# One program for everything behind the first self-attention, with the second folding spread over the second attention's last tiles and the last stage's first turns

**Profile.** How to read it: one execution, slowest core, us unless ns; L and a number is a source line. 1 busy time by engine, 2 the same in 40 slices (tenths; PEclk the granted TensorE clock), 3 DMA queues, 4 the chain that set the end, 5 groups by cost and what they waited for, 6 DMA issues and landing times. The chain is left out here.

```text
span 1059.3 us, 14179 instructions
## 1 busy us (share of the span) xinstructions
PE 991.0 (94%) x4804; PEld 612.2 (58%) x4820; DVE 609.8 (58%) x1761; ACT 535.3 (51%) x1348; POOL 208.5 (20%) x370
## 2 busy tenths in 40 slices
PE   6999999999999999986999999999976899779997
PEld 3544444444444444434876777777754476657885
DVE  2556554565545455544527888888875134526776
ACT  1555555555556555543446676676752233135552
POOL 0300000000000000020124443434421011215665
PEclk9999999999999999999999999999997899889999
DMA  9210111000012100012011101120000500010100
GB/s 322 95 36 20 36 26 36 20 19 17 21 35 80 36 20 21 20 60 80 6 46 51 51 15 56 50 70 1 1 20 1 175 20 31 30 30 30 41 31 30
DMA packets 25163, 47.40 MB, mean 45 GB/s; under 512 B 2285, under 2 KB 15748, under 8 KB 24324
## 3 DMA queue, kind: packets, MB, share of 16 engines
q1 hardware_dynamic: 25092, 46.50, 13.0%
HBM read 31.80 MB, written 14.68 MB: 44 GB/s over the span
## 5 line engine op out<-in xcount | busy, mean ns | idle before, releaser
L671 ACT ACTIVATE a_probs<-a_probs,a_negmax 128x1024 f32<-128x1024 f32 (+7 forms) x256 | 196.1, 767 | 208.2 <-DVE a_negmax L713 208.1
L713 DVE CUSTOM_DVE_ANT_0 a_probs<-a_ps_s,a_hide 128x1024 f32<-128x1024 f32 (+7 forms) x256 | 183.7, 755 | 203.8 <-PE a_ps_s L595 203.7
L595 PE MATMUL a_ps_s<-a_q_t,a_k_t 64*128 64x512 f32 (+3 forms) x768 | 158.9, 517 | 9.1 <-DVE a_negmax L713 9.1
L611 PE MATMUL a_ps_o<-a_probs,a_v_s 128*64 128x512 f32 (+3 forms) x768 | 139.6, 499 | 1.4 <-DVE a_v_s L725 1.2
L573 PE MATMUL a_ps_p<-a_xt,a_w 128*128 128x512 f32 x256 | 123.8, 617 | 8.3 <-DMA a_xt<-in_xt 7.9
L595 PEld LDWEIGHTS a_ps_s<-a_q_t,a_k_t 64*128 64x128 f32 x768 | 61.2, 185 | 82.0 <-issue 38.7
L611 PEld LDWEIGHTS a_ps_o<-a_probs,a_v_s 128*64 128x64 f32 x768 | 48.5, 137 | 84.5 <-issue 76.6
L573 PEld LDWEIGHTS a_ps_p<-a_xt,a_w 128*128 128x128 f32 x256 | 45.5, 192 | 82.2 <-issue 73.0
L152 POOL MEMSET x_vbd<- 128x6592 f32 x1 | 5.6, 5596 | 423.8 <-DVE a_v L704 423.8
L580 PEld LDWEIGHTS a_ps_p<-a_w,a_xt 128*128 128x128 f32 x512 | 60.8, 192 | 19.4 <-issue 19.4
L987 PE MATMUL t_ps_w<-k_wk,t_nt 128*128 128x390 f32 (+1 forms) x192 | 70.6, 517 | 1.4 <-ACT t_nt L1123 1.3
(11 more groups left out here) (210 smaller groups left out, 1497.1 us busy)
## 6 DMA issues: line engine op xcount, KB each, us to landing
d_heads<-a_out SPq DMA_DIRECT2D x16, 512.0 KB, 2.8
t_heads<-d_heads SPq DMA_DIRECT2D x8, 1024.0 KB, 5.5
a_w<-in_a_w SPq DMA_DIRECT2D x8, 384.0 KB, 3.9
x_wkv<-in_w_t SPq DMA_DIRECT2D x2, 1024.0 KB, 11.3
t_xb<-in_x SPq DMA_DIRECT2D x8, 256.0 KB, 5.7
d_x<-t_x SPq DMA_DIRECT2D x4, 512.0 KB, 4.9
a_xb<-d_x SPq DMA_DIRECT2D x1, 2048.0 KB, 8.5
d_x<-a_x SPq DMA_DIRECT2D x16, 128.0 KB, 1.7
```

The lines of the kernel that those rows point to most:

```text
L595: mm = pe.matmul(ps_s[:, h, lo:hi], k_t[rows, m % 2, q0:q0 + P], q_t[rows, m % 2, lo:hi], start=True, stop=True)
L611: mm = pe.matmul(ps_o[rows, lo:hi], v_s[:, j % PB, rows], probs[:, j % PB, h, lo:hi], start=j == 0, stop=last)
L671: nc.scalar.activation(probs[:, j % PB, h, kt * P:S], probs[:, j % PB, h, kt * P:S], ACT.Exp, bias=negmax[:, m % 2, j, h:h + 1], scale=-1. ...
L713: nc.vector.tensor_tensor_reduce(probs[:, j % PB, h, q0:S], ps_s[:, h, q0:S], hide[:, 0:S - q0], -1.0, 3.4e38, ALU.add, ALU.min, negmax[:, ...
```

**Old kernel.**

| what | before |
|---|---|
| median of 3 runs | 1064.64 us (1062.56 to 1066.87) |
| the profiled execution | 1061.26 us, span in the trace 1059.3 us |
| PE busy | 991.0 us (94%) |
| PEld busy | 612.2 us (58%) |
| DVE busy | 609.8 us (58%) |
| ACT busy | 535.3 us (51%) |
| POOL busy | 208.5 us (20%) |

**Task.**

```python
x = _layernorm(x + _L0_attn_ref(x, ...))    # 16 heads of 64, causal
x = _layernorm(x + _L0_xattn_ref(x, ctx_768, mask, ...))  # 16 heads, a null key
x = _layernorm(x + _L0_ffn_ref(x, w1, w2))  # quantised, 1024 hidden channels, gelu
x = _layernorm(x + _L1_attn_ref(x, ...))    # one head of 256, causal
x = _layernorm(x + _L1_xattn_ref(x, ctx_768, Wq, Wk, Wv, Wo, bo))  # 8 heads of 64
x = _layernorm(x + _L1_ffn_ref(x, W, b, ...))             # one 256 x 256 product
```

```python
# _L1_attn_ref
q = (y_all @ Wq + bq) / jnp.sqrt(dk); k = y_all @ Wk + bk; v = y_all @ Wv + bv
weights = softmax(where(causal, einsum('bid,bjd->bij', q, k), -inf))
return einsum('bij,bjd->bid', weights, v) @ Wo + bo
# _L1_xattn_ref
q = x @ Wq; k = context @ Wk; v = context @ Wv          # split into 8 heads of 64
attn = softmax(einsum('bhid,bhjd->bhij', q, k) * d ** -0.5)
return einsum('bhij,bhjd->bhid', attn, v) @ Wo + bo
```

**Patch.** One block, shared places, steps interleaved.

The four programs become one block. The attention and the folding become classes whose steps can be called one by one (`SelfAttention1`, `Folding1`), and the token stages call them at given turns. Four things move:

- The first sequence's four query projections stand in turn 17 of the first token stage (NT is 16), the first two scores in turns 18 and 19, with the matching steps on ACT and DVE.
- The second sequence's tiles run in falling width, as the first's did; before, wide and narrow ones alternated.
- The folding's 16 key and query products stand in threes of banks between the steps of tiles 12, 13 and 14 (4, 4 and 8), and its 10 value products in turn 2 of the last stage.
- The last two tiles of the attention run in turns 0 to 2 of the last stage.

The attention's and the folding's operands take the SBUF places of tensors that are no longer read, and their PSUM tiles overlap those of the token stages; waits on the earlier stage's last reads stand where the barriers stood. Loads of the folding's weights are issued once the first stage has weighed its last tile. The clearing of the folding's two operands moves to POOL, behind the first stage's turns. Most of the diff is changed indentation; its core:

```diff
-    FALLING = tuple(range(KT - 1, -1, -1))
-    MIXED = tuple(i for p in range(KT // 2) for i in (KT - 1 - p, p))
-    SEQ = [(0, i) for i in FALLING] + [(1, i) for i in MIXED]
+class SelfAttention1:
+    SEQ = [(b, i) for b in range(B) for i in range(KT - 1, -1, -1)]
...
+    def tensor(self, pe, n, between=None):
+        if 0 < n < NT - 1:
+            self.score(pe, n + 1)
+        if KT - self.NPART <= n < KT:
+            self.project(pe, n)
+        if between:
+            between()
+        self.turn(pe, n)
+        if n > 0:
+            self.weigh(pe, n - 1)
...
+    def scalar(self, act, n, between=None):
+        if 0 < n < NT - 1:
+            self.exponential(act, n + 1)
+        if KT - self.NPART <= n < KT:
+            self.take_q(act, n)
+        if between:
+            between()
+        self.turned_probs(act, n)
...
+    def vector(self, dve, n, between=None):
+        if 0 < n < NT - 1:
+            self.masked(dve, n + 1)
+        if n < NT:
+            self.inverse(dve, n)
+        if between:
+            between()
+        if n >= 2:
+            self.norm(dve, n - 2)
+        if 1 <= n <= NT:
+            self.residual(dve, n - 1)
...
+class Folding1:
+    N_KV, N_VW = 2 * NP1, 2 * NP1 + NP1 * DC
+    N = N_VW + B * len(BLK)
+    BANKS = 3
...
+        self.first = (attn.ps_s[:, 0, 512:S], attn.ps_s[:, 1, 512:S], attn.ps_t[:, 512:S])
+        self.second = (attn.ps_t[:, 0:512], attn.ps_o[:, 0], attn.ps_o[:, 1])
...
+    def tensor(self, pe, lo, hi):
+        given, attn = self.given, self.attn
+        for n in range(lo, hi):
+            i = n - self.N_VW
+            if n == 0:
+                pe.wait_ge(given.keys_in, given.keys_count)
+                pe.wait_ge(attn.maxed, NT - 4)
+                pe.wait_ge(attn.pt_out, NT - 4)
...
+            if i == 0:
+                pe.wait_ge(given.wout_in, 16)
+                pe.wait_ge(attn.pt_out, NT)
+                self.all_taken(pe, n)
+            if i in (1, 2):
+                pe.wait_ge(attn.res, NT - 2 + i)
+            if i >= self.BANKS or i < 0 and n >= self.BANKS:
+                self.taken(pe, n - self.BANKS)
...
             def turn(at, u):
+                if u == NT + 1:
+                    pe.wait_ge(pt_out, NT * NW)
+                    pe.wait_ge(xnt_out, NT)
+                    nxt.project(pe, 0)
+                    nxt.project(pe, 1)
+                if u == NT + 2:
+                    nxt.score(pe, 0)
+                if u == NT + 3:
+                    nxt.score(pe, 1)
                 at(turn_hidden, FORWARD)
...
                 at(hidden, HIDDEN)
+                if u == NT + 1:
+                    nxt.project(pe, 2)
                 at(turn_probs, SCORE)
                 at(turn_x3, FORWARD)
                 at(weigh, WEIGH)
...
+                if u == NT + 1:
+                    nxt.project(pe, 3)
                 at(values, FORWARD)

             turns(turn)
+            pe.wait_ge(res3, NT)
+            pe.wait_ge(vw_out, NT)
+            pe.wait_ge(hqt_out, NT)
+            for n in range(NT - 4):
+                nxt.tensor(pe, n)
+            for i in range(2):
+                nxt.tensor(pe, NT - 4 + i, lambda: folding.tensor(pe, i * 4, i * 4 + 4))
...
+            pool.wait_ge(o_s, NT)
+            folding.clear_operands()
+            for n in range(NT - 3):
+                nxt.rstd_of(pool, n)
...
 # the last stage, TensorE
-                def turn(at):
+            def turn(at, u):
+                if u == 0:
+                    attn.tensor(pe, NT - 2, lambda: fold.tensor(pe, 8, 12))
+                    fold.tensor(pe, 12, 16)
+                if u == 1:
+                    attn.tensor(pe, NT - 1)
+                if u == 2:
+                    attn.weigh(pe, NT - 1)
+                    fold.tensor(pe, fold.N_VW, fold.N_VW + 5)
                 at(score, SCORE)
                 at(turn_x4, 0)
+                if u == 2:
+                    fold.tensor(pe, fold.N_VW + 5, fold.N)
                 at(weigh, WEIGH)
                 at(turn_x5, FORWARD)
                 at(turn_probs, TURN)
                 at(feed_forward, FORWARD)
...
 # the last stage, VectorE
+            def turn(at, u):
+                if u == 0:
+                    attn.vector(dve, NT - 2, lambda: fold.vector(dve, 8, 12))
+                    fold.vector(dve, 12, 16)
+                if u in (1, 2):
+                    attn.vector(dve, NT - 2 + u)
+                if u == 2:
+                    fold.vector(dve, fold.N_VW, fold.N_VW + 5)
+                if u == 3:
+                    attn.norm(dve, NT - 1)
                 at(residual, LAST, YN)
                 at(soft_scores, SCORE)
                 at(norm, FORWARD, XN)
                 at(norm, LAST, YN)
+                if u == 2:
+                    fold.vector(dve, fold.N_VW + 5, fold.N)
                 at(soft_sum, SCORE)
                 at(residual, WEIGH, XN)
...
 # program
-        token_stage_0(nc, src, keep, fold_0, start, nc.sbuf_base, early_lo)
...
-        self_attention_1(nc, src, keep, fold_1.loads + fold_1.late)
-        fold_cross_attention(nc, src, keep, "x1", fold_1, NP1, CTX, False, keep.wk1, keep.vw1)
-        token_stage_1(nc, src, keep, out)
+        with nc.Block() as block:
+            attn, folding, rest = token_stage_0(nc, t, src, keep, fold_0, start, late_lo, early_lo, cross_1, block)
+            token_stage_1(nc, t, src, keep, out, rest, attn, folding, block)
```

More of the change, by code:

```diff
@@ L820, in token_stage_0 @@
         hs = early.sb("t0_hs", [P, 5, G])
+        held = early.sb("t0_held", [P, 1])
+        x3_place = early.at
+        x3 = early.sb("t0_x3", [P, G, D + 4])
         x2 = late.sb("t0_x2", [P, G, D])
@@ new lines, in _, with load, hide_keys, store @@
+        @block.sync
+        def _(sp):
+            def load(k):
+                at = k % (G // L) * L
+                if k >= G // L:
+                    sp.wait_ge(outp, (k - G // L + 1) * L)
+                    sp.wait_ge(res1, (k - G // L + 1) * L)
+                if k > 0:
+                    start.load_heads(sp, keep, k)
+                sp.dma_start(xb[:, at:at + L], src["x"][:, k * L:(k + 1) * L, :]).then_inc(x_in[k % (G // L)], 16)
+            def hide_keys():
+                last = N_KV + NP0 - 1
+                sp.wait_ge(start.hide_s, 1)
+                sp.wait_ge(by_v, count[last - 1])
+                sp.wait_ge(by_a, count[last])
+                for b in range(B):
+                    sp.dma_start(keep.wk0[P - 1:P, b, DC - 1, :].rearrange("p (h j) -> p h j", h=H0),
+                                 start.hide0[:, b:b + 1, :].broadcast_to([1, H0, J0])).then_inc(hide_in, 16)
+            def store(g):
+                sp.wait_ge(normed[X3N], g * G + G)
+                sp.dma_start(keep.x3_d[:, g * G:(g + 1) * G, :], x3[:, :, 4:D + 4]).then_inc(x3_st, 16)
+            sp.dma_start(nxt.hide[:, S - P:S], src["tri"][:, 1, :]).then_inc(nxt.hide_in, 16)
+            for k in range(NT // L):
+                load(k)
+                if k == 1:
+                    hide_keys()
+                if k >= 5 and k % 2 == 1:
+                    store((k - 5) // 2)
+            sp.wait_ge(xnt, NT)
+            sp.wait_ge(res1, NT)
+            sp.wait_ge(x3_st, 2 * 16)
+            nxt.load_tokens(sp, 0)
+            for g in range(NG - 2, NG):
+                store(g)
+            sp.wait_ge(o_s, NT)
+            for dst, of, landed in fold_1.loads + fold_1.late:
+                sp.dma_start(dst, of).then_inc(landed, 16)
+            sp.wait_ge(x2pre, NT)
+            sp.wait_ge(normed[X2N], NT)
+            sp.wait_ge(x3_st, NG * 16)
+            nxt.load_tokens(sp, 1)
+            for n in range(KT):
+                nxt.store(sp, n)
@@ new lines, in _, with null_values, take @@
+        @block.scalar
+        def _(act):
+            def null_values():
+                act.wait_ge(start.v_clear, 1)
+                act.wait_ge(given.keys_in, given.keys_count)
+                for h in range(2):
+                    rows = slice(h * DH, (h + 1) * DH)
+                    nc.scalar.copy(vbd[rows, :, :, P + h * J0:P + h * J0 + 1],
+                                   nul[rows, 1:2].rearrange("p (a b c) -> p a b c", a=1, b=1).broadcast_to([DH, NP0, B, 1]))
+            def take(lo, hi):
+                for n in range(lo, hi):
+                    if by_dve[n]:
+                        continue
+                    act.wait_ge(made, n + 1)
@@ L927, in fold @@
                     bank = banks[n % NB]
                     if n < N_KV:
-                        if n == 0:
-                            pe.wait_ge(given.keys_in, given.keys_count)
-                        if n == 1:
-                            pe.wait_ge(given.values_in, 16)
-                        at = (n % 2 * NP0 + n // 2) * P
-                        for c in range(2):
-                            mm = pe.matmul(bank[:, 0:CTXP], wkv[0:CR, c, at:at + P], ctx_t[0:CR, c, :], start=c == 0, stop=c == 1)
```

(249 more changed lines are left out.)

1636 lines of the change are left out of this document (672 added, 964 removed).

**After the run.** The kernel now needs 2.3% less time.

The kernel takes 1038.54 us (median of 4 runs, 1035.95 to 1041.44), against 1063.93 us before: a ratio of 0.9769, 95% interval 0.9747 to 0.9792, 25.4 us less. The profiled execution took 1039.72 us, its span 1037.9.

A forecast was written before the change was run, and what follows sets the result against it. TensorE was taken to bound the stretches touched, with only its holes at the stage boundaries able to pay: 14 us at the first plus net 14 at the second, 28 off 1064.6, gives 1036.5 us, range 1027 to 1049.

The forecast's parts named there:

- First boundary, forecast 14 us: End of first token stage: second attention's first projections and scores moved into its last turns, estimated to gain 14 us.
- the chains that end these turns are VectorE's and do not lengthen: First stage's last turns: reason why shorter holes take most of the moved work left by two holes' 9.4 us.
- 13.8 us of moved matmuls: First boundary: moved projections and two scores at the fast rate, 2 x 3.60 + 6.60 us, mostly absorbed by holes.
- the slow rate of the moved matmuls: First boundary: projections and scores ran alone for 16.0 us, partly slow; eight records took 6.13 us, then 3.60.
- Second boundary, forecast 14 us: Around the folding: some 17 us from idle, holes and slow matmuls, less 3 to 4 for new waits, net 14.
- the 2 us of the forecast: Last stage's first turns, 940 to 960 us: about 2 us of slow matmuls, counted as gain.
- forecast 2.6: Second boundary: the folding's first products, 6.38 us at the slow rate, take about 3.7; 2.6 us gained.
- the 3.5 us of holes: Last stage's first turns, 940 to 960 us: TensorE holes besides the load wait, 3.5 us, counted as gain.
- the new waits, forecast at 3 to 4 us: Attention's four short last tiles: softmax chain shares VectorE and ScalarE with folding's copies, in three banks; 3 to 4 us lost.
- the 9.2 us of boundary waits: Second boundary: TensorE idle of 5.45 us ahead of the folding and 3.79 us behind it goes, 9.2 us gained.

**Why the prediction was nearly right.**

The time of 1038.54 us lies 2 us above the predicted 1036.5 and inside 1027 to 1049.

- **The main cause is as forecast: work moved into TensorE's waits at the two stage boundaries.** Dropping the program boundaries alone, with every step in its old order, took 1059.7 us against 1062.95 before; this kernel, too, has GpSimd's clears of the folding's operands where the change put them, and three PSUM banks for the folding in place of eight. With the projections and first scores in the first stage's last turns as well it took 1045.8, with the second boundary's steps spread out instead 1050.9, with both 1038.5. So of some 25 us, about 3 are those of the one block, 12 to 14 those of the projections and scores, 7 to 9 those of the second boundary's steps: the folding spread out, the second sequence's tiles in falling width and the attention's last two tiles in the last stage, which no run separates. TensorE's idle time over the two boundaries fell by 15.1 us, and the same matmuls took 9.5 us less, at a granted clock of 0.87 in place of 0.75 at the first boundary and 0.99 in place of 0.94 at the second.
- **First boundary, forecast 14 us, measured 10.6: a chain got longer.** The step that failed is "the chains that end these turns are VectorE's and do not lengthen". One did: the last norm of the first stage, 128x256 out of SBUF into SBUF, took 3.95 us, not 0.41, because GpSimd was clearing the folding's operands (1.12 and 2.83 us) where the change had put that. TensorE waited 6.14 us for it, not 2.60. With the clears held back until that norm was done, the norm took 0.41 us, the stretch lost another 3.55 us, 14.1 in all, and the kernel took 1033.1 us. The trace of the kernel before had a hint of it: beside a GpSimd addition of 0.72 us (at 709.26) a norm of the same shape took 0.76 us. The Trainium skill's page "SBUF — State Buffer", section "Who interferes with whom", says that VectorE in a two-port mode and GpSimd exclude each other for a whole instruction, and that VectorE with at most one SBUF input outside such a mode is not held. The trace agrees: the norm was held until the clears had ended (829.32 to 833.27 us, the second clear to 833.12), while a masking of scores in PSUM, begun 0.21 us ahead of a clear, ran beside it in 1.08 us, 1.07 without one, and the clear took its 1.12. That the norm ran in that mode is not shown by any run here.
- **First boundary: that 14.1 us without the clash meets the forecast is partly luck.** The forecast let nearly all of 13.8 us of moved matmuls disappear into the waits. But with the clears held back TensorE's idle time in the stretch fell by 8.2 us only, from 17.5 to 9.3: the two waits of 4.71 us became 1.28 and nothing, while the wait of 2.60 us and several of 0.5 to 1.7 stayed or were new. The other 5.9 us are busy time, 38.1 us before and 32.2 then, at a granted clock of 0.75 and 0.90. The forecast counted the slow rate of the moved matmuls alone, 16.0 against 13.8 us; the first stage's own matmuls behind its waits also got faster, as the eight that took 1.92 us before and 1.03 after.
- **Second boundary, forecast 14 us, measured 14.0, but three terms were wrong and cancelled.** The waits of 5.45 and 3.79 us went, as said, and the first scores took 2.24 us, not 4.47, the 2 us of the forecast. The folding's key and value products took from 921.86 to 928.08 us before, 6.2, and 2.1 + 2.2 us in their two places after: 1.9 gained, forecast 2.6. Of the 3.5 us of holes in the last stage's first turns (0.46, 1.41 and 1.65), 0.8 stayed: 2.7 gained, forecast 3.5. And the new waits, forecast at 3 to 4 us among the small tiles, were 1.95 us in the last stage's turns (0.56 and 1.39); among the small tiles there was none, PE was busy in all of 895 to 915 us.
- **Dropping a program boundary removes only part of its wait.** The forecast put the 9.2 us of boundary waits down as gone without saying which part of the change removes them; my view afterwards gave them, and most of the 14 us, to the one block. With one block, the folding in one piece behind the attention and the first boundary as in the change, TensorE waited 2.65 us for VectorE to finish the last tile's norm and take the first product. The granted clock stood at 1.00 ahead of that wait and at 0.50 behind it, and eight records took 2.40 us in place of 1.23. That boundary's stretch was 105.1 us then, against 110.8 before and 96.8 with the folding spread. With the first boundary's steps put back as well the wait was 2.65 us again, but the same eight records took 1.40 us and the stretch 102.5: so the one block alone gave 6 to 8 us of the 14, and what such a wait costs in slow matmuls differs between executions.

**What to carry to other kernels.**

At a boundary between two stages look for the engine that still drains when the next stage could start. Merging the programs exchanges the barrier for that engine's queue: here that gave 6 to 8 us at one boundary, and at the other nothing, or a loss with the clears in the way; the kernel as a whole got 3 us faster. Work of the next stage placed into the draining turns, in every engine's queue, gave the rest, some 20 us of 25. Where a matmul engine waits some microseconds, count the slower matmuls behind the wait as part of its cost: 9.5 of the 24.6 us that the two boundaries gained were the same matmuls taking less time. And when a long clear on GpSimd is moved, look at what VectorE does out of SBUF at that time: here the clears cost 3.55 us beside a norm, and nothing that the trace shows behind it, where VectorE's next work was a masking of scores in PSUM.

**What the runs showed of the hardware.**

A VectorE norm out of SBUF into SBUF that met two GpSimd clears in a row was not done before both were: after the change it started 0.09 us behind the first and ended 0.15 us behind the second, and it took 3.95 us in place of 0.41 in all four kernels with the clears at that place. A masking with its scores in PSUM that started 0.21 us ahead of a clear took 1.08 us and the clear 1.12, as in the kernels where they did not meet. A shorter meeting, a GpSimd addition of 0.72 us from 916.56 us on and a VectorE norm at 916.62, came with a norm of 0.80 us in place of 0.40.
